# First quarter of x issued ahead of w and the bias, two dummy matmuls moved ahead of w's turning

## What was changed

The load of the first quarter of `x` is issued ahead of those of `w` and the bias, where it was issued behind them. Of the fourteen dummy matmuls around the turning of `w`, eight instead of six stand ahead of it, and six instead of eight behind ScalarE's copy.

```diff
         @block.sync
         def _(sp):
-            sp.dma_start(w_sb, w).then_inc(w_loaded, 16)
-            sp.dma_start(b_col[:, :], bias.rearrange("(p a) -> p a", a=1)).then_inc(w_loaded, 16)
-
             def load_x(n):
...
             load_x(0)
+            sp.dma_start(w_sb, w).then_inc(w_loaded, 16)
+            sp.dma_start(b_col[:, :], bias.rearrange("(p a) -> p a", a=1)).then_inc(w_loaded, 16)
             load_x(1)
             load_xt(0)
             load_xt(1)
...
-            keep_warm(6)
+            keep_warm(8)
             pe.wait_ge(consts_made, 3)
             pe.wait_ge(w_centred, 1)
             T.transpose(bank[0][:, 0:D], w_sb, ident[:, :])
...
             pe.wait_ge(wt_ready, 1)
-            keep_warm(8)
+            keep_warm(6)
             for g in range(QUADS):
```

## The program it belongs to

```python
h = proj(mobius_matvec(weight, x, C_IN), C_IN)          # x is _layernorm(x) here
hyp_bias = proj(expmap0(bias[None, :], C_IN), C_IN)
h = proj(mobius_add(h, hyp_bias, C_IN), C_IN)
x_tangent = logmap0(h, C_IN)
support_t = adj @ x_tangent
...
x = x + _L0_gnn_ref(_layernorm(x, axis=-1), adj, L0_gnn_weight, L0_gnn_bias)
x = x + _L0_ffn_ref(_layernorm(x, axis=-1)[None], L0_ffn_route_id, ...)[0]
```

## The kernel as it stood

| | |
|---|---|
| median of 3 runs | 335.58 us (335.52 to 336.35) |
| the profiled execution's own time | 336.23 us |
| its span | 334.8 us |
| TensorE busy | 321.6 us (96%) |
| VectorE busy | 285.3 us (85%) |
| ScalarE busy | 229.8 us (69%) |

### Its profile

One profiled execution on the slowest core, in us unless ns is written; L12 is line 12 of the kernel. 1 busy time (PEld: TensorE's weight loads), 2 busy tenths in 40 slices (PEclk: granted clock), 3 DMA queues, 4 the chain that ended last, 5 costly groups with the idle time before them and its releaser, 6 DMA issues.

```text
span 334.8 us, 6738 instructions
## 1 busy us (share of the span) xinstructions
PE 321.6 (96%) x1759; PEld 256.7 (77%) x1759; DVE 285.3 (85%) x790; ACT 229.8 (69%) x561; POOL 93.7 (28%) x129
## 2 busy tenths in 40 slices
PE   7859999999999999999999999999999999999995
PEld 7857444786886876886876877855599999999995
DVE  3898989789989899899899889876779999999376
ACT  2679796697885985976976976906767777777500
POOL 2000000032731031033121222311188667665000
PEclk9979999999999999999999999999999999999999
DMA  6999888989999999999999999996050000000024
GB/s 193 374 410 417 330 306 279 348 288 406 363 405 377 371 382 363 376 416 327 387 411 364 387 406 294 428 431 265 1 190 1 2 0 0 0 0 0 3 96 155
DMA packets 23685, 88.32 MB, mean 264 GB/s; under 512 B 3056, under 2 KB 4080, under 8 KB 22128
## 3 DMA queue, kind: packets, MB, share of 16 engines
q1 hardware_dynamic: 22544, 84.41, 66.6%
q0 software_dynamic: 1120, 3.67, 2.8%
HBM read 84.40 MB, written 3.67 MB: 263 GB/s over the span
## 4 chain that ended last, share of the span: by engine, by line
PE 87%; ACT 5%; DVE 4%; issue 1%; POOL 1%; DMA 1%; SPq 0%; DVEq 0%; ACTq 0%
PE banks L1327 12%; PE banks L1329 12%; PE banks L1328 12%; PE banks L1385 11%; PE banks L1393 10%; PE banks L1302 8%; PE banks L1311 7%; PE banks L1425 4%; PE banks L1355 4%; PE banks L1240 2%; PE banks L1260 2%; ACT sq L524 2%; ACT adj_hi L577 1%; DVE adj_lo L1008 1%; PE banks L1287 1%
## 5 line engine op out<-in xcount | busy, mean ns | idle before, releaser
L1008 DVE TENSOR_TENSOR adj_lo<-raw,adj_hi 128x1024 fp32r<-128x1024 f32 x98 | 116.8, 1228 | 12.3 <-ACT adj_hi L577 9.3
L577 ACT ACTIVATE adj_hi<-raw 128x1024 fp32r<-128x1024 f32 x98 | 102.7, 1070 | 22.9 <-PE banks L1329 12.9
L1327 PE MATMUL banks<-adj_hi,xt_hi 128*128 128x512 f32 x196 | 81.2, 414 | 0.4 <-DVE adj_lo L1008 0.4
L1329 PE MATMUL banks<-adj_hi,xt_lo 128*128 128x512 f32 x196 | 76.6, 391 | 0.0
L1328 PE MATMUL banks<-adj_lo,xt_hi 128*128 128x512 f32 x196 | 76.4, 390 | 0.0
L1141 DVE TENSOR_TENSOR f_w<-weff,ws 128x1028 f32<-128x1028 f32 (+1 forms) x41 | 49.6, 1211 | 5.7 <-POOL f_h L502 2.6
L502 POOL COPY f_h<-h 128x128 f32 x80 | 46.8, 617 | 24.0 <-PE banks L1385 17.5
L1327 PEld LDWEIGHTS banks<-adj_hi,xt_hi 128*128 128x128 f32 x196 | 36.8, 188 | 10.9 <-issue 2.4
L1328 PEld LDWEIGHTS banks<-adj_lo,xt_hi 128*128 128x128 f32 x196 | 36.9, 188 | 8.6 <-issue 1.7
L1329 PEld LDWEIGHTS banks<-adj_hi,xt_lo 128*128 128x128 f32 x196 | 36.8, 188 | 8.1
L1385 PE MATMUL banks<-f_h,f_w 128*128 128x128 f32 x320 | 42.2, 275 | 0.3 <-issue 0.3
(11 more groups left out here) (217 smaller groups left out, 377.3 us busy)
## 6 DMA issues: line engine op xcount, KB each, us to landing
raw<-adj_t SPq DMA_DIRECT2D x112, 512.0 KB, 6.2
weff<-wr_t SPq DMA_DIRECT2D x4, 2056.0 KB, 16.5
raw<-adj_t SPq DMA_DIRECT2D x8, 1024.0 KB, 7.7
xm<-x SPq DMA_DIRECT2D x4, 512.0 KB, 6.6
xt_in<-x_t SPq DMA_DIRECT2D x4, 512.0 KB, 8.2
xr<-x_rows POOLq DMA_DIRECT2D x8, 256.0 KB, 5.5
x_dram<-xr POOLq DMA_DIRECT2D x6, 256.0 KB, 4.9
xm<-x_dram SPq DMA_DIRECT2D x1, 1536.0 KB, 6.8
```

The costliest lines, as they stand in the source:

```text
L577: nc.scalar.activation(adj_hi[:, part_of(par, h), :], unit[h % RING], ACT.Copy).then_inc(hi_made, 1)
L1008: V.tensor_tensor(adj_lo[:, at, :], unit[h % RING], adj_hi[:, at, :].bitcast(F32), ALU.subtract).then_inc(lo_made, 1)
L1327: T.matmul(bank[par][:, :], xt_hi[:, t, :], hi, start=(t == 0), stop=False)
L1329: mm = T.matmul(bank[par][:, :], xt_lo[:, t, :], hi, start=False, stop=False)
```

## Timing with the edit

Change in run time: +0.64%.

The changed kernel takes 338.31 us in the median (337.16 to 338.69, 6 runs) where the kernel before took 335.62 (335.37 to 336.47). The ratio is 1.0064, 95% interval 1.0051 to 1.0077: slower by 2.15 us, between 1.7 and 2.6. (The ratio is not the quotient of the two medians, which lie 2.69 us apart.) The profiled execution took 338.69 us by its own time, its span is 337.3; both profiles, this one and that of before, are of executions near the slow end of their kernel's runs.

The account below looks back on a forecast made before the run. The prediction took the landing of w and the bias to bound the start: 1.75 us later, less 0.95 saved by fewer dummies behind the turning, adds 0.8 to 335.6, giving 336.4 us, range 335.2 to 337.5.

Parts of the forecast that it names:

- An earlier x buys nothing: At the start: VectorE's row statistics are off the chain, waiting 0.62 us for ScalarE's sums; w and the bias count.
- w and the bias, queued behind x, land at 5.4 us: Loads at the start: both land no earlier than x's first quarter, about 5.4 us, 1.75 us later than before.
- If w doesn't queue behind x but lands 0.45 us later than before, the time is 335.4: Alternative at the start: eight dummies hold the turning until 5.34 us, 0.75 later; the sum is -0.2 us.
- Two dummies fewer behind the turning save 0.95 us: TensorE behind the turning of w: six dummies take 2.83 us where eight took 3.78, saving 0.95 us.
- The products start 0.8 us later, and that reaches the end: 336.4 us: First products with x_t: 1.75 less 0.95 makes them 0.8 us later, carried unchanged from 335.6 to 336.4 us.
- the term for the start: The delay forecast where the first products with x_t begin: 1.75 - 0.95 = 0.8 us.
- strongest way to a slower end: Bias near 6.0 us, TensorE idle over a microsecond before the turning, slow pace longer: 1.4 + 0.7 us, ending at 337.7.
- the likeliest case: w and the bias queue behind x, products start 0.8 us later, and the kernel takes 336.4 us.
- Nothing further on takes the delay back: Behind the first products: nothing looks wide enough to absorb the 0.8 us, so it reaches the end.

## Review

### Why the prediction was wrong

The main cause of the measured 2.15 us is the order of the loads. With the first quarter of `x` in front, VectorE starts on `w` at 5.76 us instead of 3.65, and the first products of `x_t` with `w` begin 1.26 us later; in the profiled execution TensorE's slow pace (0.42 us for one product instead of 0.28), which lasted through more of the work behind it, added 1.15 to that. With the load order alone changed and the dummy matmuls left where they were, the kernel took 1.0044 times the time before (1.0027 to 1.0060, +1.5 us); with the dummies alone moved it took 0.9997 times (0.9984 to 1.0011). In the profile of the first of these two the delay was 1.24 us where the products begin (11.07 against 9.83) and 1.24 still at the first product with the adjacency matrix (31.94 against 30.70). That the moved dummies add to the loss in the new order is not shown, as the intervals of the time lost, 0.9 to 2.0 us and 1.7 to 2.6, overlap.

Point by point:

- *An earlier x buys nothing.* Right. VectorE's row statistics began at 6.47 us against 6.33, because VectorE works on `w` first, and they were off the chain before: VectorE stood idle for 0.62 us behind them, and for 0.74 after the change, until ScalarE's sums were done (16.63 and 18.39 us; VectorE went on at 16.72 and 18.48).
- *w and the bias, queued behind x, land at 5.4 us.* They were late, as forecast; the size was short by a third of a microsecond. The bias, the last of the two, landed at 5.74, 2.12 us later than before where 1.75 was forecast. With only one of the two loads behind `x` VectorE started on `w` at 6.45 or 6.66, so neither the 64 KB of `w` nor the 0.5 KB of the bias was the special one.
- *If w doesn't queue behind x but lands 0.45 us later than before, the time is 335.4.* Another queue did not bring this about. Issued on ScalarE's queue, beside `x` instead of behind it, `w` and the bias were complete at 7.2 us, and the kernel took 1.0103 times the time before. The Trainium skill says of this, in "DMA: Bandwidth & Descriptors", section "Issuing engines are not separate DMA queues", that loads issued by different engines run on the same 16 DMA engines and interleave there. With that the trace agrees: on their own queue the two loads were complete at 7.2 us, against 5.7 behind `x` and 3.6 in front of it.
- *Two dummies fewer behind the turning save 0.95 us.* On the chain it was 0.85 (2.93 against 3.78). In the old load order they could not have saved all of that. With the dummies alone moved, the products began at 9.36 instead of 9.83: the eight dummies in front made the six behind start 0.38 us later (6.43 against 6.05), and the first quarter of `x_t` landed only at about 9.36, where TensorE's weight loads had waited for it. That was a limit the prediction did not look for.
- *The products start 0.8 us later, and that reaches the end: 336.4 us.* This is the step that failed. The products started 1.26 us later (2.12 less 0.85, but for rounding); against the forecast 0.8 the bias's landing gave 0.37 more and the dummies saved 0.1 less. Then the delay did not stay as it was but grew: to 1.77 us at the fifth of the eight groups of products (quads), as twelve product instructions and not six ran at the slow pace ahead of it, and to 2.41 at ScalarE's sums of the sixth, as the next slow stretch lasted from 20.4 to 27.3 us instead of 21.2 to 24.7. So the term for the start was too small by about 0.5 us, and the growth behind it, put at nothing, was 1.15 in the profiled execution. The prediction had just this as its strongest way to a slower end (the bias near 6.0, TensorE idle over a microsecond, the slow pace through more of the first products: 337.7 us), but left it out of the likeliest case and ended its range at 337.5.
- *Nothing further on takes the delay back.* Right from the first product with the adjacency matrix on. In eight profiles, of the kernel before, the changed one and six variants of the two, the span ended between 303.9 and 304.2 us behind that product, with that product between 29.98 and 34.36 us. Ahead of it the delay can shrink as well as grow: with `w` alone in front of `x` and the bias behind, it was 1.52 us where the products begin, all of whose first eight ran at the quick pace, and 0.87 at the first product with the adjacency matrix. The way between the two took from 20.2 to 22.0 us in the eight profiles.

A second load holds the start back in the new order. The first quarter of `x_t` lands later, at 10.8 us instead of 9.4, only 0.3 us before the changed kernel's products begin at 11.09. With eleven dummies ahead of the turning, the dummies behind it were over at 9.41, and the products still waited 1.19 us for `x_t`, until 10.60. So in that profile some 0.8 us of the later start (10.60 against 9.83) could not be won back by dummies, and that kernel still took 1.0043 times the time before. Why `x_t` lands later is open: from 2.2 to 8 us the loads moved 261 GB/s before and 259 after, so they hardly moved less. It landed as quickly after its issue as before (6.3 against 6.4 us) when `w` and the bias were off that queue, but there it was issued 0.94 us earlier.

How much of the slow pace is due to the change is not settled. TensorE stood idle 1.50 us ahead of the turning where it had been idle 0.23, and keeping it at work with three more dummies brought the ratio from 1.0064 to 1.0043, with intervals that just overlap. But the pace also differs between executions: with the load order alone changed, TensorE was idle for 2.44 us and yet ran the turning at the quick pace, 0.30 us for the transpose instead of 0.45. And the eight dummies at the start, the same instructions from the same 1.43 us, took 3.78 us in the changed kernel's profile and 3.49 in that with `w` alone in front of `x`. The Trainium skill says in "TensorE: Matmul & The Clock Gate", "Part 1: The HAM clock gate", that the window in which the engine's activity is watched runs freely and does not start anew with a kernel, so that the point of change varies from run to run. The profiles agree that it varies: the 3.78 and 3.49 us above are of dummies that wait for no load.

### What to carry to other kernels

At the start of a kernel like this one, issue first the small loads that the first long dependence waits for: here a 0.5 KB load put behind or beside one of 512 KB was complete 2 to 4 us later than in front of it, while the large load in front won nothing, as the engine that reads it was busy with `w` or off the chain. Before counting on fewer dummies or an earlier operand, look for the wait that ends next: here another load landed within half a microsecond of the point that was to be moved. And a delay ahead of a TensorE that is still changing pace does not have to stay the size that it starts with (1.26 us became 2.41 in one profile here, 1.52 became 0.87 in another); give the range room for it.

### What was not expected of the hardware

Issuing `w` and the bias on a queue of their own, at the same moment as before, made them later still: complete at 7.2 us against 3.6 in front of `x` and 5.7 behind its first quarter.

At the start the granted clock in the profile cannot be trusted alone. In the kernel before it reads 1.00 from 1.4 to 20.7 us, yet eight products took 1.53 us from 9.83 and 1.16 from 14.23. The first of them took 0.42 us each, as long as one takes in the changed kernel at a granted clock of 0.50, and those from 11.1 us on 0.28. The durations of like instructions show the pace where the granted clock does not.
